# Output projection to gate matmuls: bf16 copies on GpSimd, late transposes between gate groups, first weights paced

**Profile.** How to read it: one execution, slowest core, us unless ns; L and a number is a source line. 1 busy time by engine, 2 the same in 40 slices (tenths; PEclk the granted TensorE clock), 3 DMA queues, 4 the chain that set the end, 5 groups by cost and what they waited for, 6 DMA issues and landing times.

```text
span 3444.9 us, 49158 instructions; the slowest of 8 cores (3420.0 to 3444.9 us)
## 1 busy us (share of the span) xinstructions
PE 3346.1 (97%) x15952; PEld 1534.5 (45%) x15952; DVE 1649.8 (48%) x2412; ACT 1105.2 (32%) x1932; POOL 411.2 (12%) x658
## 2 busy tenths in 40 slices
PE   7999999999999899999999999999999999999998
PEld 3444444444444444444444444444444444444443
DVE  2108688888885444444452333125444544333313
ACT  1230677777778621111111111012111111111101
POOL 1000022221112111000000000111100000000010
PEclk9998799999999999999999999999999999999999
DMA  9732022211012844365666455956446566645582
GB/s 162 130 101 58 17 70 82 54 34 34 22 29 55 216 86 76 72 116 99 118 138 145 87 100 87 195 82 123 78 69 113 102 119 140 143 86 101 87 178 68
DMA packets 142831, 333.56 MB, mean 97 GB/s; under 512 B 14263, under 2 KB 70712, under 8 KB 138748
## 3 DMA queue, kind: packets, MB, share of 16 engines
q0 software_dynamic: 89120, 213.79, 38.6%
q1 hardware_dynamic: 53468, 116.62, 10.7%
HBM read 479.20 MB, written 56.62 MB: 156 GB/s over the span
## 4 chain that ended last, share of the span: by engine, by line
PE 90%; DVE 4%; DMA 3%; issue 2%; ACT 1%; POOL 0%; DVEq 0%; SPq 0%; ACTq 0%; POOLq 0%
PE ps L611 43%; PE ps L637 13%; PE ps L545 6%; PE ps L510 6%; PE ps L484 6%; PE ps L697 6%; PE ps L460 6%; DVE Mparts L944 2%; DMA Wv<-W_attn 1%; DMA Tb<-T_scr 1%; PE ps L559 1%; PE ps L470 1%; PE ps L704 1%; DMA T_scr<-tst 0%; ACT PT L742 0%
## 5 line engine op out<-in xcount | busy, mean ns | idle before, releaser
L611 PE MATMUL ps<-Tb,ring 128*128 128x512 bf16 x4096 | 909.5, 380 | 11.9 <-DMA Tb<-T_scr 8.6
L611 PEld LDWEIGHTS ps<-Tb,ring 128*128 128x128 bf16 x4096 | 401.2, 98 | 498.9 <-issue 19.1
L742 ACT ACTIVATE PT<-ps 128x512 bf16<-128x512 f32 (+1 forms) x1088 | 570.8, 583 | 161.8 <-PE ps L510 123.3
L944 DVE TENSOR_REDUCE Mparts<-ps 128x1 f32<-128x1024 f32 x384 | 464.8, 1223 | 85.0 <-PE ps L545 78.1
L637 PE MATMUL ps<-x2fm_p,ring 128*128 128x512 bf16 x2048 | 446.4, 381 | 2.2 <-ACT fm_q L772 1.2
L545 PE MATMUL ps<-Kh,Qh 68*128 68x512 bf16 (+1 forms) x1152 | 348.9, 377 | 23.2 <-DVE Mparts L944 18.6
L510 PE MATMUL ps<-Qh,Kh 68*128 68x512 bf16 (+7 forms) x1280 | 355.1, 350 | 8.6 <-ACT PT L742 7.3
L611 PE MATMUL ps<-Ra,ring 128*128 128x512 bf16 x1536 | 342.0, 379 | 0.0
L611 PE MATMUL ps<-Rb,ring 128*128 128x512 bf16 x1536 | 342.0, 379 | 0.0
L484 PE MATMUL ps<-PT,V_all 128*65 128x512 bf16 (+12 forms) x1280 | 329.8, 350 | 2.5 <-ACT yst L757 1.2
L1177 DVE TENSOR_TENSOR u_t<-ps,p_t 128x512 f32<-128x512 f32 x64 | 44.3, 692 | 573.6 <-ACT p_t L851 573.6
(11 more groups left out here) (150 smaller groups left out, 2674.9 us busy)
## 6 DMA issues: line engine op xcount, KB each, us to landing
ring<-h1q POOLq DMA_DIRECT2D x128, 512.0 KB, 6.8
ring<-h2q POOLq DMA_DIRECT2D x128, 512.0 KB, 5.5
ring<-w1q POOLq DMA_DIRECT2D x64, 256.0 KB, 4.3
ring<-w2q POOLq DMA_DIRECT2D x64, 256.0 KB, 5.0
ring<-w3T POOLq DMA_DIRECT2D x32, 512.0 KB, 13.6
T_scr<-tst SPq DMA_DIRECT2D x30, 512.0 KB, 4.8
Tb<-T_scr SPq DMA_DIRECT2D x8, 1920.0 KB, 22.3
K_scr<-kst SPq DMA_DIRECT2D x16, 512.0 KB, 8.7
```

What stands on the lines that cost most here:

```text
L611: mm = e.matmul(bank(b), w[:, c, :], xT[:, c, :], start=(first and c == 0), stop=(c == 15), skip_group_check=not first)
L742: e.activation(PT[ti % NPT][:, q0:512], bank(4 + ti % 3, off=q0, n=512 - q0), ACT.Exp).then_inc(pt_ok, 1)
L944: e.reduce_max(Mparts[:, j, chn:chn + 1], bank(2 * (g % 2), n=width), axis=AX.X).then_inc(p1_red, 1)
```

**Starting point.**

- time, median of 3 runs: 3436.91 us (3436.04 to 3751.96)
- time of the profiled execution: 3446.49 us
- its span on the slowest core (core 1); the others: 3444.9 us; 3420.0 to 3433.0 us
- TensorE busy: 3346.1 us (97%)
- VectorE, ScalarE, GpSimd busy: 1649.8, 1105.2, 411.2 us
- chain that ended last: TensorE 90%, VectorE 4%, DMA 3%, issue 2%, ScalarE 1%
- projection (L559): first matmul 1115.8 us, last 1177.7 us
- gate of pass 0 (L637): first matmul 1181.8 us

**Computes.**

```python
# attention: causal with a linear position bias, 16 heads of 64, x is (4, 4096, 1024)
x = layernorm(x + (softmax(q @ k.T / 8 / temperature + bias) @ v) @ W_proj + b_proj)   # "x2" in the kernel
# feed-forward with ternary weights, hidden width 4096
h = silu((x @ w1.T) * s1) * ((x @ w2.T) * s2)      # the gate
h = gelu((h @ h1.T) * t1)
h = gelu((h @ h2.T) * t2)
x = layernorm(x + (h @ w3.T) * s3)
```

**Modification.**

- The bf16 copies of all 16 tiles (`cast`) move from ScalarE to GpSimd.
- The transposes of tiles 9 to 15 leave the end of the projection and the middle of gate index 1: tile 9 goes between the two halves of gate index 0, and tiles 10 and 11, 12 and 13, 14 and 15 go ahead of gate indices 1, 3 and 5 (`TURNS`). ScalarE evicts them at the same places.
- VectorE normalizes tile 11 before the statistics of the last group of four.
- The ring is turned by six slots, so that the first two gate weights load right after GpSimd's last work for attention; the next six are issued behind the copies of tiles 5, 8, 11, 12, 13 and 14 (`FIRST_LOADS`).
- `fm_q` becomes two halves at other addresses, each stored when its four tiles are there. VectorE's waits for the stores and copies move to the places where buffers are overwritten.

```diff
--- before.py
+++ after.py
@@ -132,6 +132,8 @@
 LAST_CHUNK = [i for i, (j, _, k0, width) in enumerate(P1) if last_chunk(j, k0, width)]
 
 
+FIRST_LOADS = (5, 8, 11, 12, 13, 14)
+TURNS = {1: (10, 11), 3: (12, 13), 5: (14, 15)}
 XS_TILE = list(range(6, 16)) + list(range(6))
 XS_SLOT = [u % 6 for u in range(10)] + list(range(6))
 XS_NEXT = {1: 6, 2: 7, 3: 8, 4: 9, 5: 14, 6: 15, 7: 10, 8: 11, 9: 12, 10: 13}
@@ -290,7 +292,7 @@
     x2t = [at(f"x2t{i}", (32, 36, 64, 72)[i] * KB, [128, C], F32) for i in range(4)]
     x2bf = [at(f"x2bf{i}", (40, 42, 69)[i] * KB, [128, C], BF16) for i in range(3)]
     sqd = [at(f"sqd{i}", (44 + 2 * i) * KB, [128, C], BF16) for i in range(2)]
-    fm_q = at("fm_q", 112 * KB, [128, 8, 1024], BF16)
+    fm_q = [at(f"fm_q{i}", (76, 88)[i] * KB, [128, 8, 512], BF16) for i in range(2)]
     lnst = at("lnst", 68 * KB, [128, 4, 36], F32)
 
     Ra = at("Ra", 0, [128, 3, 16, 512], BF16)
@@ -299,7 +301,8 @@
     zb = at("zb", 64 * KB, [128, 8, C], F32)
     Tb = at("Tb", 96 * KB, [128, 4, 16, 512], BF16)
     x2r = at("x2r", 112 * KB, [128, 8, C], F32)
-    ring = [at(f"ring{i}", (160 + 4 * i) * KB, [128, 2048], BF16) for i in range(NRING)]
+    ring = [at(f"ring{i}", (160 + 4 * ((i + 6) % NRING)) * KB, [128, 2048], BF16)
+            for i in range(NRING)]
     W0 = (160 + 4 * NRING) * KB
     p1_t = at("p1_t", W0, [128, 512], F32)
     u2_t = at("u2_t", W0 + 2 * KB, [128, 512], F32)
@@ -583,8 +586,6 @@
             if t % 4 == 0:
                 e.wait_ge(yn_ok, 8 * 4 + t // 4 + 1)
             project(t, range(8))
-        turn(9)
-        turn(10)
 
         def ready(name):
             slot, _, _, landed = wr.of[name]
@@ -622,15 +623,18 @@
                 w = ready(("g", p, idx)).rearrange("p (u c m) -> p u c m", u=2, m=128)
                 if idx >= 2:
                     e.wait_ge(glu_ok, 64 * p + 2 * (idx - 2) + 2)
+                if p == 0 and idx in TURNS:
+                    for t in TURNS[idx]:
+                        turn(t)
                 for ts in range(2):
+                    if p == 0 and idx == 0 and ts == 1:
+                        turn(9)
                     for u in range(2):
                         b = 4 * (idx % 2) + 2 * ts + u
                         if p == 0 and b == 4 and idx == 1:
                             e.wait_ge(z_ok, 32)
-                        if p == 0 and b == 6 and idx == 1:
-                            for t in range(11, 16):
-                                turn(t)
-                            e.wait_ge(fm_ok, 16)
+                        if p == 0 and b == 6 and idx in TURNS:
+                            e.wait_ge(fm_ok, TURNS[idx][-1] + 1)
                         if p == 1 and idx < 2:
                             e.wait_ge(zd if b % 2 == 0 else za, 8 + b // 2 - 3)
                         for c in range(8):
@@ -756,26 +760,18 @@
                     m = 65 if h % 2 == 0 else 128
                     e.copy(yst[n % 3][0:m, :], bank(7, p1=m)).then_inc(y_ev, 1)
 
-        def cast(t):
-            e.wait_ge(x2_ok, t + 1)
-            if t >= 3:
-                e.wait_ge(tr_mm, t - 2)
-            e.copy(x2bf[t % 3][:], x2t[t % 4][:]).then_inc(x2bf_ok, 1)
-
         def turned(t):
             e.wait_ge(tr_mm, t + 1)
             src = psum_bf[0:128, 1024 * (6 + t % 2):1024 * (7 + t % 2)]
             if t < 8:
                 dst = x2fm_p[:, :, 128 * t:128 * t + 128]
             else:
-                dst = fm_q[:, :, 128 * (t - 8):128 * (t - 7)]
+                dst = fm_q[(t - 8) // 4][:, :, 128 * (t % 4):128 * (t % 4) + 128]
             e.copy(dst, src.rearrange("p (c m) -> p c m", m=128)).then_inc(fm_ok, 1)
 
         for t in range(16):
             if t >= 7:
                 turned(t - 7)
-            if t >= 5:
-                cast(t - 5)
             e.wait_ge(z_ok, 2 * t + 2)
             if t >= 2:
                 e.wait_ge(zq_ok, t - 1)
@@ -786,12 +782,6 @@
                 G = (t - 1) // 4 if t < 15 else 3
                 e.wait_ge(var_ok, G + 1)
                 e.activation(lnst[:, G, 24:28], lnst[:, G, 28:32], ACT.Sqrt).then_inc(sq_ok, 1)
-        for t in range(11, 16):
-            turned(t - 2)
-            cast(t)
-        turned(14)
-        turned(15)
-
         def squares(p, nh):
             for t in range(8):
                 e.wait_ge(zs, 16 * p + 8 * nh + t + 1)
@@ -810,8 +800,13 @@
 
         for p in range(2):
             for idx in range(32):
+                if p == 0 and idx in TURNS:
+                    for t in TURNS[idx]:
+                        turned(t)
                 for ts in range(2):
                     g = 64 * p + 2 * idx + ts
+                    if g == 1:
+                        turned(9)
                     e.wait_ge(pm, pm_gate(p, idx, 2 * ts))
                     if g >= 2:
                         e.wait_ge(glu_ok, g - 1)
@@ -837,6 +832,7 @@
                         if p == 0:
                             for i in range(4):
                                 e.wait_ge(x2_st[i], 16 * 4)
+                            e.wait_ge(fm_st, 32)
                     elif li == 0:
                         e.wait_ge(tk, 6 * (32 * p + 16 + r))
                     elif r == 0:
@@ -1030,9 +1026,10 @@
                 group_scale(G - 1)
             if t >= 5:
                 normed(t - 5)
+        normed(11)
         group_stats(3)
         group_scale(3)
-        for t in range(11, 16):
+        for t in range(12, 16):
             normed(t)
 
         def t_first(q, x, r, dst):
@@ -1042,8 +1039,6 @@
             e.tensor_copy(dst(T3), p5_t[:]).then_inc(tk, 1)
 
         def t_next(q, x, r, dst):
-            if q == 0:
-                e.wait_ge(fm_st, 16)
             e.tensor_tensor(dst(T1), b12_t[:], x[:, B11, r], ALU.subtract).then_inc(tk, 1)
             e.wait_ge(tk, 6 * q + 3)
             e.tensor_tensor(p5_t[:], p5_t[:], x[:, B11, r], ALU.add).then_inc(tk, 1)
@@ -1131,10 +1126,14 @@
                     o = gate_tile(idx)
                     e.wait_ge(pm, pm_gate(p, idx, 2 * ts + 1))
                     e.wait_ge(silu_ok, g + 1)
-                    if g == 0:
+                    if g == 3:
+                        e.wait_ge(x2_st[0], 16 * 4)
+                        e.wait_ge(x2bf_ok, 13)
+                    if g == 2 * 9 + 1:
                         for i in range(4):
                             e.wait_ge(x2_st[i], 16 * 4)
                         e.wait_ge(x2bf_ok, 16)
+                    if g == 2 * 17 + 1:
                         e.wait_ge(tr_mm, 16)
                     e.scalar_tensor_tensor(
                         dst, bank(4 * (idx % 2) + 2 * ts + 1), scales[:, 1, o:o + 1],
@@ -1345,22 +1344,43 @@
             slot, pm_free, s_free, _ = wr.of[name]
             if pm_free:
                 e.wait_ge(pm, pm_free)
-            elif slot < 6:
-                e.wait_ge(z_ok, 2 * (slot + 8) + 2)
-            elif slot == 6:
+            elif slot == 0:
                 e.wait_ge(rl_st, 16 * 4)
+            elif slot == 1:
+                e.wait_ge(xs_ok, 16)
             else:
-                e.wait_ge(xs_ok, 16)
+                e.wait_ge(z_ok, 2 * (slot + 6) + 2)
             if s_free:
                 e.wait_ge(s_ok, s_free)
             return ring[slot], w_in[slot]
 
+        def cast(t):
+            e.wait_ge(x2_ok, t + 1)
+            if t >= 3:
+                e.wait_ge(tr_mm, t - 2)
+            if t:
+                e.wait_ge(x2bf_ok, t)
+            else:
+                e.wait_ge(yn_ok, 36)
+            e.tensor_copy(x2bf[t % 3][:], x2t[t % 4][:]).then_inc(x2bf_ok, 1)
+
+        def gate_load(p, idx):
+            w, got = slot_of(("g", p, idx))
+            w = w.rearrange("p (u c m) -> p u c m", u=2, m=128)
+            e.dma_start(out=w[:, 0], in_=w1q[gate_tile(idx)]).then_inc(got, 16)
+            e.dma_start(out=w[:, 1], in_=w2q[gate_tile(idx)]).then_inc(got, 16)
+
+        gate_load(0, 0)
+        gate_load(0, 1)
+        for t in range(16):
+            cast(t)
+            if t in FIRST_LOADS:
+                gate_load(0, FIRST_LOADS.index(t) + 2)
+
         for p in range(2):
             for idx in range(32):
-                w, got = slot_of(("g", p, idx))
-                w = w.rearrange("p (u c m) -> p u c m", u=2, m=128)
-                e.dma_start(out=w[:, 0], in_=w1q[gate_tile(idx)]).then_inc(got, 16)
-                e.dma_start(out=w[:, 1], in_=w2q[gate_tile(idx)]).then_inc(got, 16)
+                if p or idx >= 8:
+                    gate_load(p, idx)
             for li, hq in enumerate((h1q, h2q)):
                 for r in range(16):
                     hr = 32 * p + 16 * li + r
@@ -1477,12 +1497,13 @@
                 e.wait_ge(x2_ok, t - 3)
                 e.dma_start(out=x2_scr[128 * (t - 4):128 * (t - 3), :],
                             in_=x2t[t % 4][:]).then_inc(x2_st[t % 4], 16)
-        e.wait_ge(fm_ok, 16)
-        e.dma_start(out=x2fm_scr[:, :, 1024:2048].rearrange("c p m -> p c m"),
```

(7 more changed lines are left out.)

**Estimate beforehand.** TensorE (97% busy) was taken to bound the kernel; removing 2.5 + 6.0 + 4.0 = 12.5 us of 3437, with 1 us added by GpSimd copies and 1 us given back, gave 3424.5 us, between 3418 and 3433.

**Outcome.** The edit hardly moved the run time (-0.36%).

The changed kernel takes 3422.35 us (median; 3420.72 at the least) against 3436.47 us of the kernel before in the same comparison: a ratio of 0.9964, with a 95% interval of 0.9950 to 0.9979, or 12 us less (7 to 17). The two medians lie 14 us apart because they also hold the executions (one of six after, two of six before) in which the cores of one die ran for longer at a lower granted clock, and which the ratio leaves out. That is faster by more than the measurement is uncertain, and less than 2%.

A forecast was written before the change was run, and what follows sets the result against it.

The forecast's parts named there:

- What bounds the kernel there: Join of output projection and first gate matmuls: TensorE, 97% busy, bounds the kernel; the join is on the end-setting chain.
- The waits, 2.5 + 6.0 us: TensorE idle: 2.5 us before tile 10's transpose, 6.0 us of 7.8 us around the last five transposes; both removed.
- the clock term: Behind both gaps the granted clock fell to 0.87, 0.50 and 0.76; 1.0 + 2.0 + 1.0 = 4.0 us lost, removed.
- The copy on GpSimd: Copies moved to GpSimd: about 1.24 us each against ScalarE's 1.05; about five waiting loop transposes add 1 us.
- The way to a slower kernel that the prediction named: GpSimd casts last 2.34 us, eleven transposes each come 1.3 us later; 14 us added outweigh 12.5; time 3439 us.
- The projection loop: In the loop, 1 us lost to GpSimd's copies is given back by ScalarE's squares and roots some 0.5 us earlier, twice.
- the lost microsecond: The 1 us added in the projection loop by about five transposes waiting directly for GpSimd's slower copy.
- The weights: Paced gate weights still land well ahead of their groups, which follow at 6.9 us each.

**Why the prediction came out right, and which terms were off.**

The main cause of the measured gain is the new place of the transposes of row tiles 9 to 15. Run one after another behind the projection and inside gate index 1, they made TensorE wait for copies and evictions with nothing else to do. The run of five lowered its granted clock on all eight cores, and the gap ahead of tile 10 on four of them. With only these transposes and their evictions put back into their old places, and all else as in the changed kernel, the kernel took 3433.75 us, against 3422.35 us with the whole change and 3435 to 3437 us before (ratio to the kernel before 0.9993, 0.9979 to 1.0007: no difference shown). The stretch from the first projection matmul to the first hidden product then took 295.4 us on the median core, against 286.3 us with the whole change and 298.0 us before. Of the 11.7 us of that stretch, the place of the transposes is 9.1 us, and the rest of the change 2.6 us. Most of that rest is the move of the copies off ScalarE: with only the copies put back there the stretch took 288.5 us, 2.2 us more.

Point by point:

- **What bounds the kernel there.** The prediction said that TensorE's waits between the projection and the gate lie on the path that sets the end, so that what is removed there comes off the whole time. The trace and the times agree: the stretch fell by 11.7 us on the median core, and the whole time by 12 us (7 to 17).
- **The waits, 2.5 + 6.0 us.** The prediction counted 2.5 us of waiting ahead of tile 10 and 6.0 us around the last five transposes. The idle time of both is gone. But of the 6.0 us only 5.2 are idle time (1.85 + 1.25 + 0.85 + 1.25 us); the other 0.8 us are two transposes that took 1.01 us in place of 0.61 at the lowered clock, which the clock term did not hold, so that the sum stands. With the transposes put back, 2.96 us came back ahead of tile 10 and 3.1 us around the last five. That the second figure is not 5.2 is the other half of the change: once the copies are on GpSimd, ScalarE has only the evictions to do in that run.
- **The new places are not free.** The prediction took every copy and eviction to be hidden behind a gate group. One was not: TensorE waits 0.71 us ahead of tile 11 for the eviction of tile 9, which stands behind a table load (1.28 us) and a silu (0.69 us) on ScalarE.
- **The lost clock, 4.0 us.** The prediction added up the lowered clock behind both gaps, as read from the slowest core. When the gaps of the kernel before were filled with matmuls whose results are thrown away, the granted clock stayed at 1.00 and that core's stretch fell by 4.0 us (299.8 to 295.8); the median core's fell by 2.1 us. So the term fits the slowest core, and is about twice too large for a typical one: behind the gap ahead of tile 10 the clock fell on four of the eight cores only (48 gate matmuls in 11.6 to 12.2 us, against 10.3 to 10.5 us on the other four), behind the run of five on all. Why the same gap of 2.5 us lowers the clock on one core and not on another stays open. The Trainium skill (page "TensorE: Matmul & The Clock Gate", section "What's actually happening") says that "the default state is throttled, and activity releases the throttle"; by that rule the filling restores the clock, and the trace agrees.
- **The copy on GpSimd.** The prediction took 1.24 us for a copy of 128x1024, from a cast of 64x512 at 0.62 us; it took 1.04 us, as much as on ScalarE. The Trainium skill (page "GPSIMD Engine Reference", section "4.1 Engine selection") calls one-input elementwise work on GpSimd roughly line-rate and two-input work about twice as slow as on VectorE; the trace agrees, with 1.04 us for the copy, and 2.34 us for the add of 128x1024 against 0.69 us for a VectorE add of half that size (`L1049` of the kernel before), or at most 1.4 us for the whole size, as an estimate. The way to a slower kernel that the prediction named needed 2.34 us for the copy too.
- **The projection loop.** The prediction balanced 1 us lost to slower copies on GpSimd against 1 us gained by ScalarE's earlier squares and roots, and the loop fell by 0.9 us (61.9 to 61.0). The missed part is the lost microsecond, since the copy is as fast as before. The gain of an emptier ScalarE is real: with the copies back on ScalarE and the new places kept, the loop took 61.8 us and the stretch 288.5 us.
- **The weights.** The first gate weights, paced behind the copies, were said to land well ahead of their groups. TensorE waits for no weight in the stretch. With the loads issued as early as their slots allow, the kernel took 3422.16 us, and the stretch 286.2 us: the pacing is worth nothing here.

The forecast of 3424.5 us was 2 us above the measured time. Part of that nearness is chance: its terms, 12.5 us, were those of core 1, whose stretch was the longest before and fell by 13.5 us. Of the 1.0 us between, the loop gave 0.8 us on that core, which the sum had at nothing, and the 0.71 us wait that stayed worked against it; the rest was not taken apart. For a typical core the clock term was some 2 us too large, and the stretch fell by 11.7 us. Normalizing tile 11 before the last statistics, the split of `fm_q` and the turned ring were not tried alone; together with the copies they stand behind the 2.6 us of the rest.

**What to carry to other kernels.**

When the bottleneck engine waits in a chain of small hand-overs (copy, transpose, eviction), first look for independent work of its own to put between the links; here that gave four fifths of the gain (9.1 of 11.7 us), and taking the copies off the engine that also evicts gave most of the rest, although GpSimd copies no faster (1.04 us against 1.05 on ScalarE). Count the clock that a gap costs behind it as a term of its own, and take it from several cores, since it varies more from core to core (an estimated 1.5 to 4.3 us here) than the idle time does (7.7 to 8.3 us). Where an engine has new work from another queue, look at which hand-over stands behind something that could wait, as the eviction of tile 9 stands behind a silu here.

**What the runs showed of the hardware that was not expected.**

GpSimd's copies can hold up operations of VectorE. In the changed kernel the operations on 128x4 elements for the last group of four tiles take 0.89 and 1.00 us while a copy runs on GpSimd (timeline of VectorE and GpSimd after, core 0):

```profile
1166.10 2.54 POOL L1365 CAST x2bf<-x2t 128x1024 bf16<-128x1024 f32 x2 [2.86 <-DVE x2t L971]
1166.59 0.89 DVE L978 TENSOR_TENSOR lnst<-lnst 128x4 f32<-128x4 f32 x1
1167.40 0.15 DVE L980 TENSOR_SCALAR lnst<-lnst 128x4 f32<-128x4 f32 x1
1167.66 1.00 DVE L983 TENSOR_SCALAR lnst<-lnst 128x4 f32<-128x4 f32 x1
```

With the copies on ScalarE the same three operations take 0.16, 0.16 and 0.17 us. The two slow ones end within 0.02 us of the end of the copy that runs beside them (at 1167.47 and 1168.64 us), and they are slow on all eight cores in each of the three kernels traced with the copies on GpSimd, and on none in the kernel before and in the one with the copies put back on ScalarE. That is 1.6 us more on the chain that leads to ScalarE's square root and then to its table load, silu and eviction of tile 9. How much of the remaining 0.71 us of TensorE comes from it was not tried. A large operation is touched, too: in the changed kernel one normalization of 128x1024 takes 2.33 us, where none takes over 0.88 us with the copies on ScalarE. In the other direction, two copies on GpSimd that start while VectorE normalizes take 1.37 us, not 1.04. The Trainium skill (page "GPSIMD Engine Reference", section "8. Key points") says that GpSimd shares its SBUF interfaces with VectorE, with contention for VectorE's operations in a two-port mode or with two SBUF inputs. The first slowed operation here has two inputs, and for it the trace agrees; the second has one, and no run here shows in which mode it ran.
